# Three late modulation rows formed by matrix products on TensorE instead of weighted sums on VectorE

### Which function is being tuned?

```python
x = L0_attn_input_states                      # (4, 512, 512)
mod = (_silu(L0_c) @ L0_wmod).reshape(L0_c.shape[0], 6, 1, -1)
sa, ca, ga, sb, cb, gb = (mod[:, 0], mod[:, 1], mod[:, 2], mod[:, 3], mod[:, 4], mod[:, 5])
ga = (2 * (ga >= 0) - 1) * jnp.maximum(jnp.abs(ga), 0.25)
gb = (2 * (gb >= 0) - 1) * jnp.maximum(jnp.abs(gb), 0.25)
h = _layernorm(x, axis=-1) * (1 + ca) + sa
x = x + ga * _L0_attn_ref(h, ...)             # projection, convolution, scan, gate, norm, output product
h = _layernorm(x, axis=-1) * (1 + cb) + sb
x = x + gb * _L0_ffn_ref(h, ...)              # base product plus 2 of 8 experts of rank 16
```

### What does the change do?

Rows 3, 4 and 5 no longer pass through VectorE. `late_columns` multiplies, for each of 4 column blocks c, the four 128x128 blocks of the weights by the columns of `silu_c` and sums them in PSUM; `gate_row(5)` multiplies the broadcast columns of `silu_c` by the four 128x512 parts of the weights. The six calls of `weighted` for these rows are gone, and both pieces of such a row are freed when its products are done. Row 2, and rows 0 and 1 at the start, are formed as before.

```diff
--- before.py
+++ after.py
@@ -279,7 +279,7 @@
 
         def piece_freed(eng, p):
             if p[0] == "m":
-                if p[2] == 0:
+                if p[2] == 0 or p[1] > 2:
                     eng.wait_ge(mr_done[p[1]], 1)
                 else:
                     eng.wait_ge(ws_done[p[1]], 4)
@@ -646,14 +646,29 @@
 
             def late_columns(r):
                 p = ("MR", r)
+                pe.wait_ge(silu_done, 1)
                 claim_x(p)
-                sum_columns(x_bank(p), 0, r)
+                for k in range(2):
+                    piece_loaded(pe, ("m", r, k))
+                for c in range(KT):
+                    for k in range(KT):
+                        w = raw_at("m", r, k // 2)[:, k % 2 * D + c * P:k % 2 * D + (c + 1) * P]
+                        ins = mm(x_bank(p)[:, c:c + 1], w, silu_c[:, k:k + 1], start=(k == 0), stop=(k == KT - 1))
+                ins.then_inc(mr_done[r], 1)
 
             def gate_row(r):
                 p = ("MR", r)
                 claim_x(p)
-                pe.wait_ge(ws_done[r], 4)
-                mm(x_bank(p)[:, :], ones[:], raw_at("m", r, 0)[:, 0:D], start=True, stop=True).then_inc(mr_done[r], 1)
+                if r == 2:
+                    pe.wait_ge(ws_done[r], 4)
+                    mm(x_bank(p)[:, :], ones[:], raw_at("m", r, 0)[:, 0:D], start=True, stop=True).then_inc(mr_done[r], 1)
+                    return
+                pe.wait_ge(silu_done, 1)
+                for k in range(KT):
+                    piece_loaded(pe, ("m", r, k // 2))
+                    w = raw_at("m", r, k // 2)[:, k % 2 * D:k % 2 * D + D]
+                    ins = mm(x_bank(p)[:, :], silu_c[:, k:k + 1].to_broadcast([P, P]), w, start=(k == 0), stop=(k == KT - 1))
+                ins.then_inc(mr_done[r], 1)
 
             def dt_product():
                 pe.wait_ge(dwl_done, 1)
@@ -2017,7 +2032,6 @@
             tap(6, 0, 3)
             y_inter(10, 0)
             prefix_x(5, 3)
-            weighted(3, 0)
             y_all(10, 0)
             split_lo("o", 5, 1)
             x_dt(5, 3)
@@ -2027,7 +2041,6 @@
             weigh(11, 0)
             tap(6, 1, 3)
             x_skip(5, 3)
-            weighted(3, 1)
             tap(6, 2, 1)
             tap(6, 2, 2)
             x_weighted(5, 3)
@@ -2147,7 +2160,6 @@
             tap(7, 5, 2)
             x_dt(7, 0)
             x_weighted(7, 0)
-            weighted(4, 0)
             prefix_x(7, 0)
             tap(7, 6, 1)
             tap(7, 5, 3)
@@ -2162,7 +2174,6 @@
             tap(7, 7, 2)
             prefix_x(7, 1)
             tap(7, 7, 3)
-            weighted(4, 1)
             tap(7, 8, 2)
             split_lo("o", 7, 0)
             tap(7, 9, 1)
@@ -2182,10 +2193,8 @@
             split_lo("o", 7, 1)
             y_all(14, 0)
             y_inter(14, 0)
-            weighted(5, 0)
             x_weighted(7, 3)
             prefix_x(7, 3)
-            weighted(5, 1)
             weigh(15, 0)
             y_all(14, 1)
             weigh(15, 1)
```

### Where does the old version spend its time?

One profiled execution on the slowest core, in us unless ns is written; L12 is line 12 of the kernel. 1 busy time (PEld: TensorE's weight loads), 2 busy tenths in 40 slices (PEclk: granted clock), 3 DMA queues, 4 the chain that ended last, 5 costly groups with the idle time before them and its releaser, 6 DMA issues.

```text
span 591.9 us, 9732 instructions; the slowest of 8 cores (581.5 to 591.9 us)
## 1 busy us (share of the span) xinstructions
PE 546.4 (92%) x3217; PEld 290.3 (49%) x3217; DVE 537.2 (91%) x779; ACT 456.5 (77%) x838; POOL 320.6 (54%) x249
## 2 busy tenths in 40 slices
PE   1777999999999999999999999999989998979786
PEld 1433554555555555545554555555545554534343
DVE  5778998999899989998999899999999999999774
ACT  1575998889789887989798979987688896658431
POOL 2226698955456535553554445555564585426831
PEclk9987999999999999999999999999989999999999
DMA  8756133556343633562255433442552542334400
GB/s 237 209 166 210 48 106 90 185 196 206 110 133 114 214 108 104 183 200 93 101 168 158 173 107 108 178 143 106 179 173 78 184 156 91 114 133 179 143 0 36
DMA packets 24369, 83.18 MB, mean 141 GB/s; under 512 B 3072, under 2 KB 3584, under 8 KB 24320
## 3 DMA queue, kind: packets, MB, share of 16 engines
q1 hardware_dynamic: 24032, 82.56, 43.1%
q10 hardware_dynamic: 288, 0.00, 0.0%
HBM read 81.90 MB, written 0.66 MB: 139 GB/s over the span
## 4 chain that ended last, share of the span: by engine, by line
PE 54%; DVE 26%; issue 8%; ACT 4%; POOL 4%; DMA 3%; SPq 0%; DVEq 0%; ACTq 0%; POOLq 0%
PE bank L480 14%; PE bank L481 13%; PE bank L482 13%; DVE z L1480 7%; DMA raw<-in_w 3%; DVE wo_lo L1472 3%; PE bank L566 3%; PE bank L587 3%; PE bank L601 3%; DVE dec L1523 2%; PE bank L620 2%; DVE wx_lo L1472 2%; PE bank L594 1%; DVE g_sb L1536 1%; DVE gT_lo L1545 1%
## 5 line engine op out<-in xcount | busy, mean ns | idle before, releaser
L1480 DVE SCALAR_TENSOR_TENSOR z<-bank,conv_c,z 128x511 f32<-128x511 f32 (+3 forms) x240 | 169.0, 716 | 12.8 <-ACT z L993 11.0
L480 PE MATMUL bank<-hT_hi,wx_hi 128*128 128x512 f16 (+1 forms) x320 | 120.1, 375 | 6.4 <-DVE z L1480 4.3
L481 PE MATMUL bank<-hT_lo,wx_hi 128*128 128x512 f16 (+1 forms) x320 | 119.8, 374 | 0.0
L482 PE MATMUL bank<-hT_hi,wx_lo 128*128 128x512 f16 (+1 forms) x320 | 119.7, 374 | 0.0
L2254 POOL TENSOR_TENSOR g_sb<-g_sb,yin 128x512 f32<-128x512 f32 x32 | 50.5, 1580 | 104.1 <-DVE g_sb L1536 66.9
L993 ACT ACTIVATE z<-bank,conv_c 128x512 f32<-128x512 f32 x80 | 60.3, 755 | 46.2 <-PE bank L482 46.2
L2247 POOL TENSOR_TENSOR s_lo<-dec,s_hi 128x1024 f16<-128x1024 f32 x32 | 70.2, 2192 | 25.1 <-ACT s_hi L1057 25.1
L1049 ACT ACTIVATE dec<-dec,cols 128x128 f32<-128x128 f32 x256 | 76.7, 390 | 0.2
L2229 POOL TENSOR_TENSOR x_lo<-xdt,x_hi 128x512 f16<-128x512 f32 x32 | 41.2, 1288 | 49.8 <-ACT x_hi L1031 49.8
L1472 DVE SCALAR_TENSOR_TENSOR wx_lo<-raw,wx_hi 128x1024 f16<-128x1024 f32 x40 | 51.1, 1277 | 4.1 <-ACT wx_hi L984 4.1
L480 PE MATMUL bank<-wo_hi,gT_hi 128*128 128x512 f16 x128 | 49.7, 389 | 3.6 <-DVE gT_lo L1545 3.5
(11 more groups left out here) (187 smaller groups left out, 1238.4 us busy)
## 6 DMA issues: line engine op xcount, KB each, us to landing
raw<-in_w SPq DMA_DIRECT2D x119, 512.0 KB, 4.7
dec<-cum_dram SPq DMA_DIRECT2D x32, 512.0 KB, 4.7
xpre<-in_x SPq DMA_DIRECT2D x4, 256.0 KB, 4.6
raw<-in_x SPq DMA_DIRECT2D x2, 256.0 KB, 3.8
out<-xc SPq DMA_DIRECT2D x2, 256.0 KB, 2.0
S<-in_wdt SPq DMA_DIRECT2D x1, 256.0 KB, 11.9
raw<-in_w SPq DMA_DIRECT2D x1, 256.0 KB, 2.5
raw<-in_bb SPq DMA_DIRECT2D x1, 256.0 KB, 3.3
```

The source lines that it names most:

```text
L480: mm(out_ap, ah, bh, start=(k == 0), stop=False)
L481: mm(out_ap, ah, bl, start=False, stop=False)
L482: last = mm(out_ap, al, bh, start=False, stop=(k == n_k - 1))
L1480: V.scalar_tensor_tensor(zv, proj_bank(("A", g, j))[:, 0:w - s], conv_w(g, j, 3 - s), zv, op0=ALU.mult, op1=ALU.add).then_inc((t1_done, t2 ...
```

### How long did it take before?

| | |
|---|---|
| measured | 589.3 us, 588.91 to 589.46, 3 runs |
| profiled execution | 593.7 us; span of its slowest core (2) 591.9 us, the others 581.5 to 588.0 us |
| TensorE (PE) busy | 546.4 us, 92% |
| VectorE (DVE) busy | 537.2 us, 91% |
| ScalarE (ACT) busy | 456.5 us, 77% |
| GpSimd (POOL) busy | 320.6 us, 54% |
| chain that ended last | PE 54%, DVE 26%, issue 8%, ACT 4%, POOL 4%, DMA 3% |
| 380 to 592 us, lines of the chain | DVE z L1480 10.8%, DVE wo_lo L1472 8.9%, PE bank L480 to L482 7.4 to 7.5% each, issue 13.2% |
| 440 to 460 us | PE busy 20.0 us, DVE 18.2 us |
| 540 to 560 us | PE busy 14.9 us, DVE 17.9 us |
| one weighted-sum instruction over the whole run, median | L1581 477 ns, L1583 752, L1586 746, L1588 752 |
| columns of row 4 on TensorE | weight loads begin at 532.27 us, the next weight load (L480) at 533.18 us |

### What did the forecast say?

VectorE was taken to set the pace, TensorE close behind: 8.2 us leave VectorE, 8.0 us come to TensorE with gaps for roughly 4 to 5. Net 3 to 4 us: 589.3 - 3.3 = 586.0 us, range 582.5 to 590.0.

### Faster or slower?

New time over old: 1.0301, so slower.

The changed kernel took 607.98 us (median of 4 runs, 605.87 to 609.6), the kernel before 589.38 us in the same comparison: a ratio of 1.0301, 95% interval 1.0277 to 1.0325. It is 18.6 us slower.

A forecast was written before the change was run, and what follows sets the result against it.

The forecast's parts named there:

- VectorE sets the pace: Last third: VectorE sets the pace with TensorE close behind; three weighted sums leaving VectorE take 8.2 us off it.
- The size of the added work: TensorE, rows 3 to 5: 2.7 us more for each of two column rows, 2.6 for the broadcast row, 8.0 in all.
- TensorE's idle time, 4 to 5 us of it: Around the changed places: TensorE's gaps take roughly 4 to 5 of the 8.0 us added, about 3 at the third and fourth.
- the way to the other side: After the first place TensorE paces, its additions land in line, VectorE's freed time becomes waiting: about 591.5 us; slower 0.16.

### Why was the prediction wrong?

**The main cause: a buffer slot changed hands later.** Weights come through a ring of five slots in a fixed order. In the kernel before VectorE freed the slot of row 4's first-loaded weights at 520.2 us (core 0). With the sums gone it is freed by the columns, row 4's sixteen one-column products on TensorE, which come later, at 534.8 us. The last piece of the gate weights of group 7, the last group of heads, waits for this slot and ScalarE waits 11.0 us for the piece. TensorE then waits 6.2 us for the tile `xc`, which stands behind it in ScalarE's order. With that slot held until row 4's columns in the kernel before, and no arithmetic moved, the time rose by 8.1 us, to 598.05. With row 4's piece given space of its own in the changed kernel, and all its arithmetic kept, the time fell from 607.98 to 598.31 us. So 8 to 10 of the 18.6 us are this one hand-over.

The prediction had priced only busy times and gaps. That both pieces of such a row are freed when its products are done was known from the diff, and no term of the sum stood for it. What should have been read is who frees the slot, when, and which load waits next for it. The Trainium skill, on the page Perfetto Trace Analysis, section "Tensor Engine Instruction (MATMUL, LD_WEIGHTS)", calls ScalarE, VectorE and GpSimd strictly first in, first out. The trace agrees: `xc` began at 540.51 us, only behind the split that had waited until 539.55.

**"VectorE sets the pace" was wrong.** The prediction took it from two nearly full engines and from a chain that ran mostly through VectorE. The chain of core 0 does so too: from 380 to 592 us its largest lines of work are two of VectorE (10.4% and 9.4%), before three of TensorE (6.1 to 6.2% each). But TensorE was just as full. From 400 to 420 us it was busy for 20.00 of 20 us on seven of the eight cores; only on core 2, from which the prediction read, did it have 1 us of idle time. On core 0 no wait of TensorE for another engine is on record from 300 to 420 us. Core 0 of the kernel before, with TensorE's busy time behind the length of the stretch:

```profile
380.00:400.00 20.00, 20.00 (x125) 10.93 (x123) 19.68 (x31) 17.06 (x35) 9.50 (x9) 1.00 0.40 141
400.00:420.00 20.00, 20.00 (x138) 10.89 (x136) 19.57 (x27) 14.51 (x24) 11.08 (x8) 1.00 0.45 156
```

What less work on VectorE is worth shows in the changed kernel with a quarter of the one-column products in rows 3 and 4, in which TensorE does as many products there as before. Of the 2.7 us taken from VectorE at row 3, only 0.7 us came back in TensorE's lag on core 0 (its start times less those of the kernel before). It was the same 0.7 us in the changed kernel (a lag of 4.7 us at 416, 4.0 at 434; 0.7 on cores 1 and 3 as well), and between 434 and 522 us nothing more was won. With row 3 alone on TensorE the kernel took 592.69 us, 2.7 more, where the reasoning would have it no slower.

**The size of the added work was right, its place was not.** Sixteen one-column products were to take 3.6 us and took 3.49 (412.32 to the next load at 415.81); four took about 0.8, so 2.7 us are added for each row, as forecast. A broadcast row takes 3.45 us instead of 0.87, 2.6 more, also as forecast, which makes 8.0 us for the three rows. But TensorE's idle time, 4 to 5 us of it, was to absorb part of it, and it absorbed nothing that can be seen: on core 0 the lag grew by the whole 2.7 us at row 4 (4.0 to 6.7), and at row 5 by 4.3 us at once (14.3 to 18.6) and 3.0 by the last product (17.3). At row 3 there was no idle time on seven cores. Why the idle time at the other places took nothing was not tested.

**The clock was left out.** Behind the columns of row 3 the granted clock was 0.58 on core 0 (416 to 420 us), where the kernel before had 1.00: part of the stretch ran at 1.2 GHz in place of 2.4. The step there is 4.4 us, 2.7 of products, so about 1.7 us is clock. With a quarter of the products in rows 3 and 4 the clock stayed at 1.00 there and the step vanished. No term of the prediction stood for it. Behind TensorE's wait for `xc` the clock was at 0.50 as well: of the 8.6 us step there the wait is 6.2 us, and most of the rest is work at the lower clock.

**The account.** Taking each run against its own runs of the kernel before: row 3 costs 2.7 us (592.69 - 589.96), row 5 another 3.6 (6.3 for both), row 4's own products and their clock 2.9 (598.31 with its slot freed, less 595.41 with row 4 left alone). This makes 9.2, and the held slot is the rest, 9.4 of 18.6. The intervals of these runs are 1.5 to 3.5 us wide to either side, so the split between the three rows is rough. That about half is the slot does not rest on it, as two direct runs gave 8.1 and 9.7 us. The slowdown that was named as the way to the other side, 591.5 us, had TensorE's products in line but neither slot nor clock.

### What carries over to other kernels?

When work moves to another engine, write down for each buffer that it reads who frees it before and after, at what time, and which load or write waits for it; follow that through the in-order engines to the first engine that is full. Judge which engine sets the pace on several cores and by its own waits: here VectorE had the largest lines of the chain, and 2.7 us less of its work gave 0.7. If a piece must be held longer, give it space outside the ring: swapping its load with a neighbour's passed most of the wait on (604.4 us against 598.3 with space of its own).

### What was not expected of the hardware?

- TensorE was fully busy by the record while it ran the one-column f32 products (3.60 of 3.60 us from 412.3), and right behind them the clock was granted at 0.61 (415.9 to 419.4), part of it at 1.2 GHz. With four such products in a row in place of sixteen it stayed at 1.00. Over 400 to 420 us the clock was 0.86 to 0.95 on all eight cores of the changed kernel, and 1.00 on all eight with four. The sixteen do not always bring it down: in the changed kernel with space of its own for row 4's piece, it was below 1.00 from 528.8 to 540 us, behind row 4's sixteen, on four of the eight cores and 1.00 on the other four. So a PE that the profile shows as busy does not mean that the clock holds.

```profile
412.30:415.90 3.60, 3.60 (x35) 3.60 (x34) 2.25 (x4) 0.65 (x2) 1.27 (x2) 1.00 0.00 0
415.90:419.40 3.50, 3.50 (x12) 1.32 (x12) 3.05 (x3) 0.00 (x0) 2.70 (x2) 0.61 0.29 102
```

- A wait is paid twice. Behind row 4 TensorE was idle from 537 to 541.5 us and then worked at a granted clock of 0.50, which is 1.2 GHz. The Trainium skill, on the page TensorE: Matmul & The Clock Gate, section "HAM oscillation — how this bites in real kernels", says that waiting for a transfer can send TensorE back to half clock; the trace agrees, where TensorE waited for ScalarE and ScalarE for the transfer.

```profile
537.00:541.50 4.50, 0.00 (x0) 0.00 (x0) 0.86 (x1) 1.95 (x3) 0.00 (x0) 0.50 1.02 309
541.50:546.00 4.50, 4.30 (x10) 1.98 (x11) 3.58 (x6) 4.47 (x8) 2.50 (x2) 0.50 0.92 361
```

The wait is enough for this without the sixteen columns. In the kernel before with row 4's slot held until its columns are done there are four columns and the wait, and on core 0 the clock fell in the wait and stayed at 0.50 behind it (first two rows); from 530 to 545 us it was below 1.00 on all eight cores (0.66 to 0.88). In the changed kernel with space of its own for row 4's piece there are sixteen columns and no wait behind them, and on core 0 the clock was 0.65 (third row).

```profile
530.50:534.90 4.40, 0.00 (x0) 0.00 (x0) 1.03 (x1) 2.12 (x4) 0.00 (x0) 0.75 0.94 337
534.90:539.40 4.50, 4.47 (x11) 2.15 (x12) 3.59 (x6) 4.47 (x8) 2.50 (x2) 0.50 0.89 362
532.30:536.30 4.00, 4.00 (x35) 1.97 (x33) 2.92 (x5) 2.00 (x3) 1.33 (x1) 0.65 0.72 264
```
